# Local attention in blocks of 64 queries, and packed head outputs in both attentions of a decoder kernel

## The chip, the cores and the metric

One NeuronCore of a Trainium2 chip runs the whole kernel as one program. The engines are named as in the profile: PE (TensorE matmul), PEld (its weight load), DVE (VectorE), ACT (ScalarE), POOL (GpSimd) and SP (SyncE, which issues most DMAs). The metric is the device time of one execution in microseconds (us); lower is better.

## What is computed

The reference is a two-layer decoder on x of 8 x 512 x 256 with a context of 8 x 1601 x 256. Only the first two of its six sublayers matter here. Local attention (16 heads of 16, a window of 32 keys to either side, a slope on the distance):

```python
q = (x @ Wq.T), k = (x @ Wk.T), v = (x @ Wv.T)          # heads of 16
scores = q . k / sqrt(16) + slopes * (pos_q - pos_k)
scores = where(|pos_q - pos_k| <= 32, scores, -inf)
x = layernorm(x + (softmax(scores) @ v) @ Wo.T)
```

Cross attention is the same on 1601 context rows, without slope or window and with biases:

```python
x = layernorm(x + (softmax(q . k / sqrt(16)) @ v) @ Wo.T + bo)
```

A mixture of experts, a memory layer, a second cross attention and a quantized feed-forward layer follow and are not touched.

## The kernel before

The program runs its sublayers one after the other, each in its own block with barriers between: `project_split` (q and k of local attention, each split into three bf16 parts that together carry the f32 value), `window_attention`, `project_split` again, `project_context`, `cross_attention`, and then the untouched ones.

`window_attention` goes over 8 batches, 4 groups of 4 heads in each (a unit: 32 in all) and 4 tiles of 128 queries in each unit (an item: 128 in all). A tile of 128 queries sees 192 keys. The operands `kq` and `qq` hold on their partitions 96 rows of split parts (six products of parts, `KPART` and `QPART`) and 15 more rows: three for the parts of the row maximum and twelve for the slope. Per item PE does `first_scores` (L606 and L608: queries as weights, 192 keys moving, then the mask added by a matmul with the identity, for 4 heads), from which DVE takes the row maximum (L770). A unit's maxima are split into three bf16 parts (L786 to L790), turned by PE into rows (`rows_pe`, L648, 16 transposes a unit in two steps of 8) and copied by ACT into `qq` (L654). Then `second_scores` (L622 and L624: keys as weights, 128 queries moving, in a part of 128 keys and one of 64, with the maximum already subtracted, and mask matmuls) fill two banks, ACT takes two exponentials (L706), and `times_v` (L636) multiplies with the values, four heads beside one another in four column tiles of 32, 16 of 32 rows for the values and the rest for ones, so that a row also gives the sum of the probabilities.

The order on PE is written out: for each item second scores, the values product of the item before, the first scores of the item two units on, then the steps of `plan`: the next batch's values (`v_pe`, L587), the row transposes, and the closing of the batch before (`Tail`: four `out` and four `turn`). `out` (L339) multiplies the scaled outputs `oT` with `woP`, one term for each of the four head groups, half of whose rows are zero. `turn` (L343) transposes the normalised tokens. All these steps share the bank `misc` and wait until it is freed. `over_batches` runs batch 0, a loop of three rounds of two batches, and batch 7.

Scaling (`Tail.pool_scale`) is done by POOL once a batch: the sums `den` are moved by 4 DMAs, DVE inverts them, POOL stores the inverse to DRAM, loads it spread over the partitions by 4 DMAs, and multiplies all of `oT` (L413). `Tail.pool` then waits for the variances, keeps the new tokens and stores their transpose. SP issues for a unit 12 loads of q and k parts and a load of zeros, each after the second scores of the same group of the batch before; with the first group it also loads the next batch's x (`xw`, L573), used by `v_pe`.

`cross_attention` uses the same `Tail` with its own bank ring; its order is unrolled, with first scores in halves of 801 and 800 keys, second scores of 512 queries, and outputs in the first units of the next batch. It already turns the maxima of a unit by one transpose, and SP places the rows by three DMAs.

Of the kernel before, what the change touches and what calls it, by code (L numbers as in the profile page):

```python
# [11 lines left out]
BF16 = mybir.dt.bfloat16  # L12
# [4 lines left out]
P = 128  # L17
# [14 lines left out]
KPART = (0, 0, 1, 1, 0, 2)  # L32
QPART = (0, 1, 0, 1, 2, 0)
# [220 lines left out]
class Tail:  # L254
# [9 lines left out]
    def __init__(self, nc, ctx, g, sem, mem, d, bo, xT_out, heads=None, terms=None, factor=1.0, row=None,  # L264
# [4 lines left out]
        self.terms = terms or (lambda par, k: [(self.oT[:, par, h, k * P:(k + 1) * P], self.woP[:, h, :])  # L269
                                               for h in range(HG)])  # L270
        if heads:
            self.woP = mem.sb("woP", [P, HG, D])
# [3 lines left out]
            self.spread = mem.sb("spread", [P, HG * S])  # L276
# [42 lines left out]
    def load(self, sp):  # L319
        if self.heads:  # L320
            sp.dma_start(self.woP[:, :, :], self.d[self.heads + "_WoP"].rearrange("(c p) n -> p c n", p=P)).then_inc(self.c_loaded, 16)
# [73 lines left out]
    def pool_scale(self, pool, b, par):  # L395
# [69 lines left out]
def window_attention(nc, g, d, q_parts, k_parts, xT_out):  # L465

    ITEMS = HG * QT
    SCORED = 2

    at_item = {0: [("v", 0)], 3: [("v", 1)], 4: [("v", 2)], 7: [("v", 3)], 8: [("v", 4)],
               9: [("out", 0)], 10: [("out", 1)], 11: [("out", 2)], 12: [("out", 3)],
               14: [("turn", 0), ("turn", 1)], 15: [("turn", 2), ("turn", 3)]}
    ROWS_AT = (1, 2)  # L480
    INVERT_AT = 3
    NORMALIZE_AT = 13
    AHEAD = SHIFTED + 2
    in_first = SHIFTED + 2 * HG
    per_batch = in_first + len(TAIL_STEPS)

    def plan(b):

        first, last = isinstance(b, int) and b == 0, isinstance(b, int) and b == B - 1
        n = AHEAD if first else AHEAD + in_first + (b - 1) * per_batch  # L490
        out, i = [], 0
        for k in range(ITEMS):
            row = [step for step in at_item.get(k, []) if (not last if step[0] == "v" else not first)]
            if k % QT in ROWS_AT and not (last and k // QT == HG - 1):
                row.append(("rows", ROWS_AT.index(k % QT)))
# [2509 lines left out]
```

## Time and profile before

| | us |
|---|---|
| median of 3 runs (4004.85 to 4010.38) | 4007.77 |
| the profiled execution | 4004.07 |
| its span, first to last instruction | 4002.4 |
| local attention, first DMA issue to its last store's issue (77.4 to 652.3) | 575 |
| its main loop (117 to 607) | 490 |
| cross attention's loop (1024 to 2290) | 1266 |

The table's stretches are read from the timeline by the first and last instruction of each stage. PE is busy 84% of the span, DVE 56%, ACT 46%, POOL 11%. A matmul's recorded time holds its latency too, so that neighbours overlap; what a group of matmuls costs is read from the start of its first to the start of the next group's first.

### The profile page before, as it was taken

What the parts mean: (1) busy time and instruction counts of PE and PEld (TensorE: products, weight loads), DVE (VectorE), ACT (ScalarE), POOL (GpSimd) and SP (SyncE); (2) the same over time, 40 slices, a digit from 0 to 9 for tenths busy, and PEclk for the clock granted to TensorE, in tenths of its full rate; (3) what the DMA queues carried; (4) which work ended last, traced back from release to release, by engine and by line L of the source; (5) the groups of instructions that cost most, each with busy time, mean ns of one, the idle gap of its engine ahead of it and who ended that gap; (6) DMA issues with size and microseconds to landing.
All of it is one profiled execution on the core that took longest, in us unless ns stands there. A gap on an engine that the chain in (4) does not pass through costs nothing. (4 is left out here: it accounts for less than half of the span.)

```text
span 4002.4 us, 54773 instructions
## 1 busy us (share of the span) xinstructions
PE 3343.4 (84%) x19386; PEld 1787.0 (45%) x19386; DVE 2261.2 (56%) x3582; ACT 1833.7 (46%) x3319; POOL 440.9 (11%) x470
## 2 busy tenths in 40 slices
PE   6999995596999999999999945699954799999754
PEld 3667662263233333333333324366632466666512
DVE  6433342364878787777878601244446656665275
ACT  4545442340576766766667621122221334443256
POOL 0011111002001101001010024300032000000001
PEclk8999997797899999999999976899976899999985
DMA  7534333755344635445353134111124111111011
GB/s 221 128 81 93 80 63 114 265 183 118 46 58 63 97 59 81 69 74 81 47 73 53 28 111 184 58 46 45 47 80 142 42 39 59 62 44 39 21 50 42
DMA packets 281985, 328.59 MB, mean 82 GB/s; under 512 B 82697, under 2 KB 235922, under 8 KB 279428
## 3 DMA queue, kind: packets, MB, share of 16 engines
q1 hardware_dynamic: 267652, 282.16, 30.5%
q0 software_dynamic: 14080, 43.01, 3.9%
q8 instruction: 164, 2.69, 0.3%
q14 instruction: 89, 0.73, 0.1%
HBM read 222.05 MB, written 101.75 MB: 81 GB/s over the span
## 5 line engine op out<-in xcount | busy, mean ns | idle before, releaser
L1429 DVE TENSOR_REDUCE xa_half_max<-xa_pA 128x1 f32<-128x801 f32 (+1 forms) x1024 | 973.5, 986 | 258.9 <-PE xa_pA L1318 215.2
L1407 ACT ACTIVATE xa_probs<-xa_pB 128x512 f32<-128x512 f32 (+1 forms) x1664 | 887.6, 600 | 409.9 <-PE xa_pB L1328 407.0
L1318 PE MATMUL xa_pA<-xa_kx,xa_qx 96*128 96x512 bf16 (+2 forms) x2048 | 539.3, 346 | 67.0 <-DVE xa_half_max L1429 36.4
L1328 PE MATMUL xa_pB<-xa_qx,xa_kx 99*128 99x512 bf16 (+1 forms) x1664 | 558.0, 382 | 4.8 <-ACT xa_probs L1407 4.8
L1342 PE MATMUL xa_pO<-xa_probs,xa_v 128*32 128x512 f32 (+1 forms) x3328 | 443.9, 604 | 4.4
L1318 PEld LDWEIGHTS xa_pA<-xa_kx,xa_qx 96*128 96x128 bf16 x2048 | 150.2, 98 | 582.5 <-DVE xa_half_max L1429 415.7
L1328 PEld LDWEIGHTS xa_pB<-xa_qx,xa_kx 99*128 99x128 bf16 (+1 forms) x1664 | 164.4, 99 | 229.5 <-ACT xa_probs L1407 102.4
L770 DVE TENSOR_REDUCE wa_negmax<-wa_pA 128x4 f32<-128x768 f32 x128 | 122.2, 957 | 243.4 <-PE wa_pA L608 240.7
L1762 PE MATMUL et_p<-ek_w,et_xT 128*128 x568 | 257.6, 596 | 1.2 <-ACT et_xT L1800 1.1
L2190 PE MATMUL mx_pS<-mx_cn,mx_pT 128*128 128x256 f32 (+1 forms) x832 | 191.0, 387 | 13.8 <-ACT mx_probs L2312 13.8
L2170 PE MATMUL mx_pS<-mx_cT,mx_qk 128*128 128x512 f32 (+1 forms) x512 | 183.2, 510 | 7.0 <-ACT mx_qk L2259 7.0
L1800 ACT ACTIVATE et_xT<-et_px 128x256 f32<-128x256 f32 x71 | 27.2, 383 | 340.5 <-PE et_px L1754 340.5
L2190 PEld LDWEIGHTS mx_pS<-mx_cn,mx_pT 128*128 128x128 f32 (+1 forms) x832 | 159.5, 194 | 45.6 <-ACT mx_probs L2312 23.0
L706 ACT ACTIVATE wa_probs<-wa_pB 128x512 f32<-128x512 f32 (+1 forms) x256 | 142.0, 591 | 70.8 <-PE wa_pB L624 69.3
L1762 PEld LDWEIGHTS et_p<-ek_w,et_xT 128*128 128x128 f32 x568 | 108.5, 191 | 108.6 <-issue 105.1
L622 PE MATMUL wa_pB<-wa_qq,wa_kq 111*128 111x128 bf16 (+1 forms) x1024 | 149.1, 224 | 6.6 <-issue 6.6
L1823 DVE TENSOR_TENSOR et_h<-et_p,ek_b 128x512 f32<-128x512 f32 x71 | 49.1, 691 | 183.7 <-PE et_p L1762 183.7
L624 PE MATMUL wa_pB<-identb,wa_mask 128*128 128x128 bf16 (+1 forms) x1024 | 147.2, 221 | 0.0
L2170 PEld LDWEIGHTS mx_pS<-mx_cT,mx_qk 128*128 128x128 f32 x512 | 90.6, 189 | 108.9 <-issue 108.4
L991 PE MATMUL pc_acc<-pc_cT,pc_wk 128*128 128x404 f32 x256 | 98.8, 534 | 48.4 <-DVE pc_rest L1104 35.3
L1778 PE MATMUL et_py<-ek_w,et_hT 128*128 x568 | 134.5, 380 | 0.8 <-DVE et_y L1836 0.8
L2505 DVE TENSOR_REDUCE mx_negmax<-mx_pS 128x1 f32<-128x1601 f32 x32 | 58.4, 1825 | 124.0 <-PE mx_pS L2170 123.3
(322 smaller groups left out, 4933.7 us busy)
## 6 DMA issues: line engine op xcount, KB each, us to landing
xa_kx<-kx_parts SPq DMA_DIRECT2D x192, 200.1 KB, 7.7
kx_parts<-pc_parts SPq DMA_DIRECT2D x64, 303.0 KB, 3.2
wa_kq<-k_parts SPq DMA_DIRECT2D x192, 72.0 KB
mx_cT<-in_cT SPq DMA_DIRECT2D x8, 1601.0 KB
vx<-pc_vs SPq DMA_DIRECT2D x50, 256.0 KB
wa_qq<-q_parts SPq DMA_DIRECT2D x192, 64.0 KB
xa_qx<-qx_parts SPq DMA_DIRECT2D x192, 64.0 KB, 8.2
xa_v_raw<-vx SPq DMA_DIRECT2D x32, 384.0 KB
```

The costliest lines, as they stand in the source:

```text
L622: pe.matmul(out, kq[0:ROWS, hg, j, qt * P + lo:qt * P + hi], qq[0:ROWS, hg, j, qt * P:(qt + 1) * P], start=True, stop=False)
L624: mm = pe.matmul(out, mask[:, edge_of(qt), lo:hi], g.identb[:, :], start=False, stop=True)
L706: act.activation(probs[0:m, k % 2, i, :], pB[i][0:m, :], ACT.Exp).then_inc(exped, 1)
L1318: mm = pe.matmul(pA[h][:, at - lo:at - lo + w], qx[0:SPLIT, hg, j, qt * P:(qt + 1) * P], kx[0:SPLIT, hg, j, at:at + w], start=True, stop=True)
L1328: pe.matmul(bank(what)[0:m, :], kx[0:ROWS_B, hg, j, kt * P:kt * P + m], qx[0:ROWS_B, hg, j, :], start=True, stop=True).then_inc(scored, 1)
L1342: mm = pe.matmul(pO[j * VT:(j + 1) * VT, :], v[0:m, u % HG, kt, j, :], probs[0:m, slot_of(u, kt, j), :], start=(kt == 0), stop=(kt == KT - ...
L1407: act.activation(probs[0:m, slot_of(u, kt, j), :], bank(("second", u, kt, j))[0:m, :], ACT.Exp).then_inc(exped, 1)
L1429: dve.tensor_reduce(half_max[:, tile, h:h + 1], pA[h][:, 0:HALF[h + 1] - HALF[h]], AX.X, ALU.max, negate=True).then_inc(half_maxed, 1)
L1762: mm = pe.matmul(p[j % 2][:, :], xT[:, j % 2, c, :], w[:, bass.ds(e, 1), c, :].rearrange("p a h -> p (a h)"), start=(c == 0), stop=(c == K ...
L1778: mm = pe.matmul(py[:, 0:D], hT[:, j % 2, c, :], w2[:, bass.ds(e, 1), c, :].rearrange("p a n -> p (a n)"), start=(c == 0), stop=(c == HC - 1))
L2170: mm = pe.matmul(pS[:, at:at + w], qk[:, c, q * P:(q + 1) * P], cT[:, b % 2, c, at:at + w], start=(c == 0), stop=(c == KC - 1))
L2190: mm = pe.matmul(pO, pT[0:m, kt, :], cn[0:m, unit // QT % 2, kt, :], start=(kt == 0), stop=(kt == KT - 1))
```

## The change

The change writes `window_attention` anew, keeps its name and place, and alters `Tail`.

- Each tile of 128 queries is worked as two windows of 64 queries with 128 keys each. `first_scores` begins with one mask matmul of 512 columns for all four heads, then eight matmuls, each with 64 queries as weights and 128 keys moving, the two windows going to the lower and the upper half of the output partitions; the maximum's rows and three slope rows' places are reordered so that first scores use 108 rows. `second_scores` is one mask matmul of 512 columns, then eight with 128 keys as weights and 64 queries moving, into one bank; ACT takes one exponential. `times_v` does eight products of 128 keys and 64 queries, each started and stopped by itself.
- The values get extra tiles, shifted by 64 tokens, by two DMAs a batch (`shift_v`).
- The maxima of a unit become rows by one transpose, a copy on ACT, and three DMAs of SP (`place_rows`), which are in SP's order between the key loads and the query loads of a unit four ahead; the next batch's x and the shift follow these in the first and the third unit of a batch.
- `kq` and `qq` have 8 slots instead of 4. Three banks `pB` are used in turn by second scores, rows, values and closing steps; `pA` has three banks, `pO` two. The order is unrolled for all 32 units, with no loop on any engine.
- Turns of a batch come one batch later; POOL does scale (b-1), store (b-2), keep (b-1).
- `Tail`, in both attentions: eight DMAs move the 16 useful rows of each head from `oT` into `oc`, two tiles of 128 rows; the inverse is spread by eight DMAs, POOL multiplies half as many elements, and `out` has two terms instead of four.

```diff
-        self.terms = terms or (lambda par, k: [(self.oT[:, par, h, k * P:(k + 1) * P], self.woP[:, h, :])
-                                               for h in range(HG)])
+        self.terms = terms or (lambda par, k: [(self.oc[:, c, k * P:(k + 1) * P], self.wo[:, c, :])
+                                               for c in range(KC)])
...
+        for a in range(2):
+            for j in range(HPG):
+                at = a * (P // 2) + j * DK
+                pool.dma_start(self.oc[at:at + DK, :, :],
+                               self.oT[j * VT:j * VT + DK, par, :, :].rearrange("p (c a) t -> p a c t", a=2)[:, a, :, :])\
+                    .then_inc(self.oc_moved, 16)
         pool.wait_ge(self.inv_ready, b + 1)
...
-        for j in range(HPG):
-            pool.dma_start(self.spread[j * VT:(j + 1) * VT, :], self.inv_dram[j:j + 1, :].to_broadcast([VT, HG * S]))\
-                .then_inc(self.inv_spread, 16)
-        pool.wait_ge(self.inv_spread, b * (16 * HPG) + 16 * HPG)
-        o = self.oT[:, par, :, :].rearrange("p h t -> p (h t)")
-        pool.tensor_tensor(o, o, self.spread[:, :], ALU.mult).then_inc(self.o_scaled, 1)
+        for a in range(2):
+            for j in range(HPG):
+                at = a * (P // 2) + j * DK
+                row = self.inv_dram[j:j + 1, :].rearrange("j (c a t) -> j a c t", a=2, t=S)[:, a, :, :]
+                pool.dma_start(self.spread[at:at + DK, :, :], row.to_broadcast([DK, KC, S])).then_inc(self.inv_spread, 16)
+        pool.wait_ge(self.oc_moved, b * (32 * HPG) + 32 * HPG)
+        pool.wait_ge(self.inv_spread, b * (32 * HPG) + 32 * HPG)
+        pool.tensor_tensor(self.oc[:, :, :], self.oc[:, :, :], self.spread[:, :, :], ALU.mult).then_inc(self.o_scaled, 1)
...
+    v_at = {4: 0, 5: 1, 6: 2, 7: 3, 8: 4}
+    out_at = {10: 0, 11: 1, 12: 2, 13: 3}
+    turn_at = {0: 0, 1: 1, 2: 2, 3: 3}
+    ROWS_AT, INVERT_AT, NORMALIZE_AT = 1, 4, 15
...
+            def place_rows(u):
+                sp.wait_ge(rows_copied, u + 1)
+                for i in range(MAXR):
+                    sp.dma_start(qq[SCORE_ROWS + i:SCORE_ROWS + i + 1, u % SLOTS, :, :].rearrange("a j (q t) -> a (j q) t", t=P),
+                                 max_rows[i * HPG * QT:(i + 1) * HPG * QT, u % 2, :]).then_inc(rows_set, 16)
+
+            def shift_v(b):
+
+                sp.wait_ge(v_copied, (b + 1) * VTILES)
+                after(sp, pv_done, (b - 1) * ITEMS)
+                sp.dma_start(v[0:HALFQ, b % 2, 1:2 * QT:2, :, :], v[HALFQ:P, b % 2, 0:2 * QT:2, :, :]).then_inc(v_shifted, 16)
+                sp.dma_start(v[HALFQ:P, b % 2, 1:2 * QT:2, :, :], v[0:HALFQ, b % 2, 2:2 * QT + 1:2, :, :]).then_inc(v_shifted, 16)
...
+            for u in range(U):
+                b, hg = u // HG, u % HG
+                if u + HG < U:
+                    load_keys(u + HG)
+                if u + 1 < U:
+                    place_rows(u + 1)
+                if u + HG < U:
+                    load_queries(u + HG)
+                if hg == 0 and b + 1 < B:
+                    load_x(b + 1)
+                if hg == 2 and b + 1 < B:
+                    shift_v(b + 1)
...
+            pe.matmul(to[:, :, :], g.identb[:, :], mask[:, 0, edge_of(qt), :, :], start=True, stop=False, skip_group_check=True)
             for j in range(HPG):
-                out = pA[qt % 2][:, j // 2, j % 2 * WIN:(j % 2 + 1) * WIN]
-                pe.matmul(out, qq[0:ROWS, hg, j, qt * P:(qt + 1) * P], kq[0:ROWS, hg, j, qt * P:qt * P + WIN],
-                          start=True, stop=False)
-                mm = pe.matmul(out, g.identb[:, :], mask[:, edge_of(qt), :], start=False, stop=True)
+                for w, queries, keys in windows(qt):
+                    mm = pe.matmul(to[w * HALFQ:(w + 1) * HALFQ, j, :], qq[0:SCORE_ROWS, sl, j, queries],
+                                   kq[0:SCORE_ROWS, sl, j, keys], start=False, stop=True, skip_group_check=True)
             mm.then_inc(first_scored, 1)
...
+            pe.matmul(bank(what)[:, :], g.identb[:, :], mask[:, 1, edge_of(qt), :, :], start=True, stop=False, skip_group_check=True)
+            for j in range(HPG):
+                for w, queries, keys in windows(qt):
+                    mm = pe.matmul(to[:, j, w, :], kq[0:ALL_ROWS, sl, j, keys], qq[0:ALL_ROWS, sl, j, queries],
+                                   start=False, stop=True, skip_group_check=True)
+            mm.then_inc(scored, 1)
...
+            for w, queries, keys in windows(qt):
                 for j in range(HPG):
-                    mm = pe.matmul(pO[j * VT:(j + 1) * VT, qt * P:(qt + 1) * P],
-                                   v[0:m, par, qt + i, hg * HPG + j, :], probs[0:m, k % 2, i, j * P:(j + 1) * P],
-                                   start=(i == 0), stop=(i == 1), skip_group_check=True)
+                    mm = pe.matmul(pO[u % ORING][j * VT:(j + 1) * VT, queries], v[:, b % 2, 2 * qt + w, hg * HPG + j, :],
+                                   probs[:, n % 2, j, w, :], start=True, stop=True, skip_group_check=True)
             mm.then_inc(pv_done, 1)
```

## Rows read from the trace of the kernel before

**Rows 1.** Busy time by stage: us, then PE, PEld, DVE, ACT, POOL; clock, DMA, GB/s.

```profile
117.00:607.00 490.00, 458.02 (x5952) 337.97 (x5949) 192.53 (x403) 246.36 (x410) 82.62 (x90) 0.98 0.37 83
610.00:663.00 53.00, 12.13 (x40) 7.99 (x40) 6.61 (x18) 1.66 (x5) 12.48 (x14) 0.61 0.15 41
1024.00:2290.00 1266.00, 1236.02 (x7068) 416.74 (x7066) 1000.18 (x1320) 872.60 (x1690) 112.39 (x150) 1.00 0.45 64
```

**Rows 2.** Waits of PE, 117 to 607: us in total, times, longest.

```profile
PE wa_pB L622 <- issue: 6.6, 2, 3.3
```

**Rows 3.** Timeline of PE, 331 to 337.5: start, us, operation, count [idle before].

```profile
331.56 1.97 PE L339 MATMUL wa_misc<-wa_woP,wa_oT 128*128 128x256 f32 x8 [0.71 <-POOL wa_oT L413]
334.24 0.61 PE L648 MATMUL wa_misc<-identb,wa_max_parts 128*3 128x128 bf16 x8 [0.72 <-DVE wa_y L375]
334.78 0.23 PE L622 MATMUL wa_pB<-wa_qq,wa_kq 111*128 111x128 bf16 x1
334.85 0.22 PE L624 MATMUL wa_pB<-identb,wa_mask 128*128 128x128 bf16 x1
...
335.20 0.22 PE L624 MATMUL wa_pB<-identb,wa_mask 128*128 128x128 bf16 x1
335.35 0.24 PE L622 MATMUL wa_pB<-wa_qq,wa_kq 111*64 111x128 bf16 x1
...
335.93 0.78 PE L636 MATMUL wa_pO<-wa_probs,wa_v 128*32 128x128 f32 x16
336.64 0.26 PE L606 MATMUL wa_pA<-wa_kq,wa_qq 111*128 111x192 bf16 x1
...
337.33 0.41 PE L339 MATMUL wa_misc<-wa_woP,wa_oT 128*128 128x256 f32 x1
```

**Rows 4.** Weight loads by line and shape, 100 to 700: busy, mean ns | idle before.

```profile
L622 PEld LDWEIGHTS wa_pB<-wa_qq,wa_kq 111*64 111x64 bf16 x512 | 53.6, 110 | 13.7 <-issue 0.2
...
L622 PEld LDWEIGHTS wa_pB<-wa_qq,wa_kq 111*128 111x128 bf16 x512 | 48.4, 98 | 19.6 <-issue 10.9 <-ACT wa_probs L706 0.4
...
L648 PEld LDWEIGHTS wa_misc<-identb,wa_max_parts 128*3 128x3 bf16 x512 | 27.7, 85 | 30.6 <-issue 16.5 <-DVE wa_y L375 8.4 <-ACT wa_xt L354 4.3
```

**Rows 5.** Timeline of PE in cross attention, 1213 to 1216.

```profile
1213.78 0.51 PE L1318 MATMUL xa_pA<-xa_kx,xa_qx 96*128 96x512 bf16 x2
1214.13 0.59 PE L1328 MATMUL xa_pB<-xa_qx,xa_kx 99*128 99x512 bf16 x2
```

**Rows 6.** Timeline of PE at a loop edge of local attention, 292 to 298.

```profile
296.73 0.29 PE L622 MATMUL wa_pB<-wa_qq,wa_kq 111*128 111x128 bf16 x1 [3.32 <-issue]
...
297.13 0.31 PE L622 MATMUL wa_pB<-wa_qq,wa_kq 111*128 111x128 bf16 x1
```

**Rows 7.** Timelines of SP, PE and DVE at the start of local attention.

```profile
106.75 0.43 SPq L576 DMA_DIRECT2D x_tokens<-in_x  x1
...
117.45 0.22 PE L622 MATMUL wa_pB<-wa_qq,wa_kq 111*128 111x128 bf16 x1
...
122.03 0.18 DVE L786 CAST wa_max_parts<-wa_negmax 128x16 bf16<-128x16 f32 x1 [3.32 <-DMA x_tokens<-in_x]
```

**Rows 8.** DMA landings in us: line L573 (wa_xw), then issues with KB and median.

```profile
DMA to landing us min/median/max: 4.3/5.1/9.4
...
xa_kx<-kx_parts SPq DMA_DIRECT2D x192, 200.1 KB, 7.7
...
wa_den<-wa_oT POOLq DMA_DIRECT2D x32, 8.0 KB, 1.8
```

**Rows 9.** Timeline of POOL while the last batch of local attention is closed.

```profile
609.83 0.81 POOL L445 DMA_DIRECT2D xT<-wa_xt  x1 [3.76 <-ACT wa_xt L354]
613.79 1.95 POOL L400 DMA_DIRECT2D wa_den<-wa_oT  x4 [3.15 <-DMA xT<-wa_xt]
...
628.14 4.49 POOL L413 TENSOR_TENSOR wa_oT<-wa_oT,wa_spread 128x2048 f32<-128x2048 f32 x1 [5.29 <-DMA wa_spread<-wa_inv_dram]
```

**Rows 10.** Timeline of PE while the last batch of cross attention is closed.

```profile
2349.25 8.81 PE L339 MATMUL xa_pB<-xa_woP,xa_oT 128*128 128x256 f32 x32 [20.25 <-POOL xa_oT L413]
```

More of the change, by code:

```diff
@@ L487, in plan @@
[L487 to L495, printed above, removed]
-            numbered = []
-            for step in row:
-                i += 1
-                numbered.append((step, n + i))
-            out.append(numbered)
-        return out
@@ L503, in number_of @@
-    def number_of(b, step, items=range(ITEMS)):
-        return [n for k in items for s, n in plan(b)[k] if s == step][0]
-    def later(b, hg, k):
-        return b + (hg + k) // HG, (hg + k) % HG
-    def exists(b):
-        return not (isinstance(b, int) and b >= B)
-    after_last = AHEAD + in_first + (B - 2) * per_batch + 2 * (HG - 1) + len(TAIL_STEPS)
+    HALFQ = P // 2
+    U, ITEMS = B * HG, HG * QT
+    SLOTS, RING, ARING, ORING = 2 * HG, 3, 3, 2
+    VTILES = QT + 1
+    PARTS = MAXR * HPG * QT
@@ new lines, in window_attention, with use @@
+    closes = [("out", q) for q in range(QT)] + [("turn", q) for q in range(QT)]
+    last_closes = [(B - 2, step) for step in closes[QT:]] + [(B - 1, step) for step in closes]
+    last_use, number = [], {}
+    def use(what):
+        number[what] = len(last_use)
+        last_use.append(what)
+    for s in range(VTILES):
+        use(("v", 0, s))
+    use(("rows", 0))
+    for u in range(U):
+        for qt in range(QT):
+            use(("second", u, qt))
+            for step in steps_at(u, qt):
+                use(step)
@@ new lines, in rows_pe, with rows_act @@
+        def rows_pe(pe, u):
+            pe.wait_ge(parts_ready, u + 1)
+            wait_bank(pe, ("rows", u))
+            pe.transpose(bank(("rows", u))[:, :].bitcast(BF16)[0:PARTS, 0:P],
+                         max_parts[:, :, :].rearrange("p i k -> p (i k)"), g.identb[:, :]).then_inc(rows_turned, 1)
+        def rows_act(act, u):
+            act.wait_ge(rows_turned, u + 1)
+            after(act, rows_set, (u - 1) * (16 * MAXR))
+            act.activation(max_rows[:, u % 2, :], bank(("rows", u))[:, :].bitcast(BF16)[0:PARTS, 0:P], ACT.Copy)\
+               .then_inc(rows_copied, 1)
@@ new lines, in _ @@
+            act.wait_ge(sides_ready, 1)
+            for h in range(H):
+                act.activation(qq[fixed, h // HPG, h % HPG, :], pos_q[fixed, :], ACT.Copy, scale=side[fixed, 0, h:h + 1])\
+                   .then_inc(qq_const, 1)
+            act.wait_ge(ones_set, 1)
+            for s in range(VTILES):
+                v_act(act, 0, s)
+            rows_act(act, 0)
+            for u in range(U):
+                for qt in range(QT):
+                    n = u * QT + qt
+                    act.wait_ge(scored, n + 1)
+                    after(act, pv_done, n - 1)
+                    act.activation(probs[:, n % 2, :, :, :].rearrange("p j w t -> p (j w t)"), bank(("second", u, qt))[:, :],
+                                   ACT.Exp).then_inc(exped, 1)
+                    if qt == 0 and u >= 1:
+                        copy_o(u - 1)
+                    for step in steps_at(u, qt):
@@ L733, in _ @@
             made = sem("made")
-            ready = sem("ready")
             count = [0]
```

497 lines of the change are left out of this document (249 added, 248 removed).

## The prediction

> **What bounds the kernel now.** I read first the busy time by stage: local attention's main loop, from its first to its last second scores, lasts 490 us, and PE works in 458 of them while ACT works 246 and DVE 193; the closing of its last batch (610 to 663) is a chain with PE at 12 of 53; cross attention's loop (1024 to 2290) has PE at 1236 of 1266 [rows 1]. So in both loops time is what PE issues, one instruction after another, and what ACT and DVE save is worth nothing by itself. Next the waits of PE in local attention: small; the largest single ones are two loop edges ("issue"), 6.6 us together [rows 2]. Then the timeline of one item of 128 queries, to price PE's pieces by the distance from one piece's first start to the next piece's [rows 3]: second scores 334.78 to 335.93, 1.15 us; values product 335.93 to 336.64, 0.71; first scores 336.64 to 337.33, 0.69. Sum 2.55 us, times 128 items 326 us of the 490. The rest is 62 row transposes of 8 (0.61 each), 28 output steps (1.97 each), the values of the next batch, the turns, and 17 us of waits.
>
> **PE, item by item.** All of it lies on the path.
> Second scores: 16 matmuls of 128 columns become one mask matmul of 512 and eight of 64. Columns cost 0.437 ns: 512 and 289 of them (801) take 0.35 us from 1213.78 to 1214.13 [rows 5]. So the mask is 0.22 us. An eight-fold step of 64 columns costs 28 ns each if only the columns count; no row shows such a matmul. The nearest are 128-column ones with a full weight load, 58 ns apart (six steps from 334.85 to 335.20) [rows 3]; a load as long as a recorded one, 98 ns, would be the worst. Loads of 3 columns last 85 ns and of 128 columns 98 [rows 4], so 125 columns more cost 13 ns and most of a load is latency that is hidden in a stream: I take 35 ns. A change of column tile costs about 0.09 us (335.35 comes 0.15 after 335.20, where 0.06 is the step). Second scores: 0.22 + 0.28 + 0.09 = 0.60 us; bounds 0.54 (28 ns), 0.78 (58) and 1.10 (98).
> Values product: 16 passes as before, each with half the columns. Four column tiles overlap (16 passes of 128 f32 columns in 0.71). If passes, not columns, set it, it stays 0.71; if columns, 0.41 with the change of tile. I take 0.52.
> First scores: one mask matmul, 0.22; two tile changes, 0.18 to 0.24; eight of 128 columns on alternating halves, 28 ns apart if the halves overlap as the quarters do in the values product, 58 if not. 0.69 to 0.92; I take 0.75.
> Item: 1.87 us for 2.55, times 128: 87 us less (bounds: 1.64, 116 less; 2.41, 18 less; with 98 ns loads 2.73, 23 more).
> The Trainium skill, TensorEngine Tiling (Array Packing), section Performance Considerations, speaks against this edit: each matmul has some 60 cycles of overhead, and a dimension that is already small should not be cut further. If that overhead, an estimated 25 ns by that page, came on top of the columns of the 24 small matmuls, the item would be back near 2.4 us; the trace has no matmul so small, so no run here yet shows it. The same page says that column tiling disables the fast weight load; here the rows agree in direction, the load of 64 columns lasting 110 ns and that of 128 lasting 98 [rows 4].
>
> **The other edits in the loop.** Rows: 16 transposes of a unit (two times 0.61 [rows 3]) become one; about 0.15 with its tile change; 31 units times 1.07 is 33 us less. Outputs: two terms instead of four, 0.98 less each, 28 in the loop: 27 us less. Three ring banks replace the one bank that outputs, turns, values and rows share, and the loop is written out: I take the 17 us of waits as gone (bounds 10 and 25; after a loop edge PE's clock is also low, the same matmuls 0.10 apart [rows 6]). ACT loses one exponential of two and long copies, DVE a third of each maximum; both have slack, so zero. They would not bind at 1.87 us an item either: before the change DVE spends 193/128 = 1.5 us an item and ACT 246/128 = 1.9, and both lose work [rows 1].
>
> **Waits that it adds.** (a) The values of the next batch need its x. Before, SP issued that load a batch ahead; now it is issued in the batch's first unit, behind place_rows (which waits for ACT's copy after item 1) and six query loads. Row transpose ends some 4.9 us into that unit, ACT 0.3, three issues 1.9, six loads 2.8 (an issue holds SP 0.43 us [rows 7], and the short scattered ones are taken at 0.6): x issued at about 10, landed 4.3 to 5.1 us later [rows 8], at 15. PE asks for it after item 4, at about 11.5. PE stands some 3.6 us, with exponentials, outputs and everything behind it, 7 times: 25 us (bounds 10 to 35). (b) Rows now travel by SP's queue: transposed at 4.9, copied 5.3, issued 7.2, landed about 2 us later (a small transfer lands in 1.8 [rows 8]) against second scores of the next unit at 9.7 to 11.8. Marginal: 8 us in all (0 to 20). (c) The scaled outputs: POOL issues 21 DMAs instead of 9 a batch (0.49 each, 1.95 for four [rows 9]), but multiplies half the elements. By my count they are ready 27 to 30 us into the batch and asked for at 28: 4 us in all (0 to 20). (d) In the first batch DVE splits unit 1's maxima only after x_tokens has landed; before, that load was issued at 106.75 and the split began at 122.03, late by 3.3 [rows 7]. It is now issued behind 50 loads, the shift of the values and the rows, near 109, and 15 us to land as before: unit 1 begins near 130 and 8 us are lost beyond before. (e) After each stand of over 3 us the clock is low for a while, as at the loop edge: 10 us in all. Sum 55 us (20 to 90).
> Loop: -87 -33 -27 -17 +55 = -109 us.
>
> **Ahead of and behind the loop.** Constants: 16 of 32 products move from DVE to ACT, the mask cast lies beside; first scores near 100; rows of unit 0 land near 111 behind the loads, against the first second scores at 117.45 [rows 7]: 6 us less (2 to 8). Closing of the last batch: POOL scaled only after its store of batch 6 had been issued (609.83) and landed (den issued at 613.79); now it scales first: 4 less. The chain from 613.79 to the end of the product (628.14 plus 4.49) [rows 9] grows by some 1.2 us (eight packing DMAs of 0.49 stand ahead of the inverse's store, most of them beside the wait for it) and by 1.96 (four more spread DMAs), and shrinks by 2.25 of the 4.49 and some 2 of the landing, with half the bytes: 1 less. Four outputs without the shared bank 5 less, turns 1 less: 11 us (5 to 14).
>
> **Cross attention.** 28 outputs at 0.98 in a loop where PE hardly waits [rows 1]: 27 us less; its last batch 2 less, since after the first output DVE sets the pace (32 passes take 8.81 us [rows 10]). 29 us (17 to 33). What would take its cover away: PE's neighbours DVE (1000 of 1266) and ACT (873) have room.
>
> Sum: -109 -6 -11 -29 = -155. The profiled execution took 4004.07 us (span 4002.4 and 1.7 around it), 3.7 below the median 4007.77, so 3849 by the profiled one, which I forecast.
>
> **Rivals.**
> A. Small matmuls keep their distance of 58 ns whatever their columns. For: no row shows a shorter distance between bf16 matmuls with their own loads. Against: 13 ns for 125 columns of a load. The item is 2.41; the loop gets 69 us back, of which the stands (a) and (b) give up 17, as PE asks later: 3901.
> B. Slower than before: the rows' landing takes the place of PE. A unit cannot be shorter than 7.2 us (rows copied and issued) plus the landing L. In the forecast a unit is 11.8 us with its stands; the whole gain of 155 us is gone when it is 16.6, from L = 9.4 us. At L = 10, 32 units of 17.2 are 550 us against 378: 4021. For: cross attention's loads, on the same queue, land in 7.7 us [rows 8], and here key loads and, once a batch, the 1 MB shift of values lie ahead. Against: DMA is at 0.37 in this loop [rows 1], and a longer unit empties the queue.
> C. Halves overlap fully and the stands are small (20 us): item 1.64: 3849 - 29 - 35 = 3785.
> D. The stands are double (outputs late in every batch, clock low for longer): 3904.
> E. Packing does not help cross attention, as PE's time moves into waits for maxima: 3876, inside the forecast's own range.
>
> **How the numbers follow.** Forecast with E (3815 to 3880) 0.5; A 0.2; D 0.1; C 0.13; B 0.06; no difference 0.01. The range 3780 to 3935 takes in forecast, A, D and most of C and leaves out B, a 98 ns load (3849 + 110 less shorter stands) and the best case. A measurement of this kernel can tell about 0.2% (8 us) from no change. Faster 0.93, same 0.01, slower 0.06.
>
> **What would show it.** Starts of the eight 64-column matmuls 35 ns apart (28: C, 58: A); first scores in about 0.75; one PE wait per batch for wa_xw of 3 to 4 us at the first value step; L of the row placement; PE waits for oc; output steps 1.0 in both attentions; cross attention's loop some 27 us shorter. I am wrong if PE's pieces are not shorter, or if PE's idle time in the loop exceeds 90 us.

## The result and the profile after

The changed kernel takes 3869.93 us (median; 3867.99 to 3876.83), the kernel before 4008.58 us in the same session: ratio 0.9658, 95% interval 0.9642 to 0.9675. That is 139 us less, where 155 were forecast, and inside the range. The profiled execution took 3870.66 us, with a span of 3868.9.

Where the 133.5 us of the two spans went, by the first starts of the stages' instructions: local attention up to the next stage's first matmul 105 us (670.55 before, 565.43 after; 126 forecast, head and closing included), cross attention 27.4 us (below; 29 forecast). Within local attention: the first second scores start at 113.8 instead of 117.45 (3.7 less; 6 forecast), the loop lasts 400.5 us instead of 490 (89.5 less; 109 forecast), and the closing from there to the next stage's first matmul takes 51 us instead of 63.5 (12.5 less; 11 forecast). So what is to be explained is 20 us in the loop.

The loop by stretches, in the changed kernel (columns as in [rows 1]):

```profile
114.00:176.00 62.00, 33.41 (x544) 22.11 (x550) 15.06 (x40) 13.89 (x28) 0.00 (x0) 0.75 0.56 137
...
300.00:362.00 62.00, 49.84 (x778) 34.03 (x787) 27.01 (x65) 21.33 (x45) 20.96 (x32) 0.91 0.58 139
...
sum 401.00, PE 288.89 PEld 196.42 DVE 159.12 ACT 121.21 POOL 107.46; mean PE 41.27 PEld 28.06 DVE 22.73 ACT 17.32 POOL 15.35
```

PE, busy in 458 of 490 us before, is busy in 289 of 401, and the granted clock of these stretches is 0.75 to 0.91, where it was 0.94 to 1.00. PE has become much faster and now stands. (This trace lacks some matmul records, 17 of the 128 second-score masks among them, so its busy time is a little low.) What it stands for, in the loop:

```profile
PE wa_pB L698 <- DMA wa_qq<-wa_max_rows: 41.5, 14, 7.6
PE wa_pB L662 <- DMA wa_xw<-in_xT: 28.0, 7, 5.6
PE wa_pB L721 <- DVEq L852: 19.3, 1, 19.3
...
PE wa_pB L341 <- POOL wa_oc L423: 6.5, 2, 5.7
```

Second scores wait for the placed rows, the first value step of each batch for its x, the transpose of unit 1's rows for VectorE (which waits for x_tokens), the outputs for the scaled heads: 95 us together. One item of 128 queries at the full clock, from one mask of the second scores to what follows the item:

```profile
302.11 0.39 PE L698 MATMUL wa_pB<-wa_mask,identb 128*128 128x512 bf16 x1
302.33 0.40 PE L701 MATMUL wa_pB<-wa_qq,wa_kq 111*128 111x64 bf16 x8
302.66 0.43 PE L714 MATMUL wa_pO<-wa_probs,wa_v 128*32 128x64 f32 x16
303.02 0.39 PE L685 MATMUL wa_pA<-wa_mask,identb 128*128 128x512 bf16 x1
303.34 0.41 PE L688 MATMUL wa_pA<-wa_kq,wa_qq 108*64 108x128 bf16 x8
303.69 1.13 PE L662 MATMUL wa_pB<-wa_wvT,wa_xw 128*128 128x256 f32 x4
```

Second scores 0.55 us, values product 0.36, first scores 0.67: 1.58 us for 2.55 [rows 3]. The same pieces behind a stand, in a kernel whose local attention is the changed kernel's own (e4 below):

```profile
293.75 2.07 PE L693 MATMUL wa_pB<-wa_wvT,wa_xw 128*128 128x256 f32 x4 [4.25 <-DMA wa_xw<-in_xT]
295.62 0.63 PE L729 MATMUL wa_pB<-wa_mask,identb 128*128 128x512 bf16 x1
...
298.30 1.76 PE L693 MATMUL wa_pB<-wa_wvT,wa_xw 128*128 128x256 f32 x4
299.99 0.24 PE L752 MATMUL wa_pB<-identb,wa_max_parts 128*48 128x128 bf16 x1
300.16 0.39 PE L729 MATMUL wa_pB<-wa_mask,identb 128*128 128x512 bf16 x1
...
301.74 1.13 PE L693 MATMUL wa_pB<-wa_wvT,wa_xw 128*128 128x256 f32 x4
302.71 0.38 PE L729 MATMUL wa_pB<-wa_mask,identb 128*128 128x512 bf16 x1
```

The item behind the stand takes 2.68 us (295.62 to 298.30) and the next 1.58 (300.16 to 301.74); the value steps take 1.87 and 1.69 us where the next takes 0.97. The granted clock (third column from the end) behind the stand and later, by stretches of e4:

```profile
295.60:298.30 2.70, 2.70 (x35) 1.53 (x33) 0.00 (x0) 0.98 (x2) 2.37 (x5) 0.50 0.29 70
300.10:302.70 2.60, 2.60 (x39) 1.78 (x39) 0.69 (x1) 1.13 (x3) 0.84 (x1) 1.00 0.17 54
```

0.50 and 1.00: the one runs at 1.2 GHz, the other at 2.4. So this stand of 4.25 us costs a further 2.7 us (0.90, 1.10 and 0.72). How many of the masks of the second scores run at the lower level, in the loop of e4 (its line of the groups: busy, mean; and the line's own view: minimum, median, maximum):

```profile
L729 PE MATMUL wa_pB<-wa_mask,identb 128*128 128x512 bf16 x127 | 54.5, 429 | 38.2 <-DMA wa_qq<-wa_max_rows 38.0
...
L729 PE MATMUL wa_pB<-wa_mask,identb x128: 379/390/634, 112.4 to 509.7; 128*128 128x512 bf16 x128
```

The mean stands 39 ns above the median, the lower level 244 ns above it: about 16% of the masks.

How a wait for the rows comes about, at the start of a batch in the changed kernel (timeline, all engines):

```profile
366.24 0.64 SPq L618 DMA_DIRECT2D wa_v<-wa_v  x1
...
366.93 6.03 SPq L593 DMA_DIRECT2D wa_kq<-k_parts  x6
...
370.32 0.24 PE L721 MATMUL wa_pB<-identb,wa_max_parts 128*48 128x128 bf16 x1
...
370.60 0.27 ACT L727 ACTIVATE wa_max_rows<-wa_pB 48x128 bf16<-48x128 bf16 x1 [1.66 <-PE wa_pB L721]
...
373.00 1.84 SPq L610 DMA_DIRECT2D wa_qq<-wa_max_rows  x3
...
376.94 0.61 PE L698 MATMUL wa_pB<-wa_mask,identb 128*128 128x512 bf16 x1 [3.21 <-DMA wa_qq<-wa_max_rows]
```

The rows are copied at 370.87; SP is busy with key loads, slowed by the shift of the values issued ahead of them, until 372.96; three issues last until 374.84; PE goes on at 376.94, 2.1 us later. From the transpose to the landing 6.6 us pass, and in these two items PE has 3.4 us of work. The waits lie in two places. At the first units of seven batches they are 29.7 of the 41.5 us: there SP is late as here, the rows are issued 2.7 to 7.9 us after the transpose and land 1.2 to 2.1 us after the last issue. At the second units they are 11.9 us: there SP issues the rows 0.6 to 1.1 us after the transpose, and they still land later than PE asks, which is 4.0 us after the transpose (3.4 in the first of these batches).

### The profile page after: what moved, and what is told of

Read it like the earlier page. It is cut to its first block and busy times, and to the rows that moved or that the text cites. A ratio compares the mean times of both kernels' runs of the same rounds, so it can differ in the third digit from the quotient of the medians.

```text
span 3868.9 us, 50213 instructions
## 1 busy us (share of the span) xinstructions
PE 3140.4 (81%) x17806; PEld 1616.0 (42%) x17882; DVE 2222.8 (57%) x3565; ACT 1717.3 (44%) x3175; POOL 505.9 (13%) x663
## 5 line engine op out<-in xcount | busy, mean ns | idle before, releaser
L837 DVE TENSOR_REDUCE wa_negmax<-wa_pA 128x4 f32<-128x512 f32 x128 | 88.5, 693 | 199.0 <-PE wa_pA L688 196.5
L786 ACT ACTIVATE wa_probs<-wa_pB 128x512 f32<-128x512 f32 x128 | 76.4, 597 | 146.1 <-PE wa_pB L701 144.6
L2658 POOL TENSOR_TENSOR mx_rstd<-mx_veps,minus_half 128x4 f32<-128x4 f32 x24 | 24.2, 1008 | 728.9 <-DVE mx_veps L2512 728.9
L1394 PEld LDWEIGHTS xa_pO<-xa_probs,xa_v 128*32 128x32 f32 (+1 forms) x3328 | 66.6, 108 | 122.5 <-issue 96.2
```

The costliest lines, as they stand in the source:

```text
L786: act.activation(probs[:, n % 2, :, :, :].rearrange("p j w t -> p (j w t)"), bank(("second", u, qt))[:, :], ACT.Exp).then_inc(exped, 1)
L837: dve.tensor_reduce(negmax[:, u % 2, :, qt], pA[n % ARING][:, :, :], AX.X, ALU.max, negate=True).then_inc(maxed, 1)
L1394: mm = pe.matmul(pO[j * VT:(j + 1) * VT, :], v[0:m, u % HG, kt, j, :], probs[0:m, slot_of(u, kt, j), :], start=(kt == 0), stop=(kt == KT - ...
```

## The experiments

All edits are to the changed kernel, and every kernel was timed against the kernel before on the same chip; so I compare its ratio with 0.9658, and 0.01 of ratio is 40 us. Each ratio has a half-width of about 0.0017, the difference of two 0.0024 (10 us): smaller differences are not told from none.

**e4: packing undone in cross attention.**

```
-        self.terms = ... [(self.oc[:, c, ...], self.wo[:, c, :]) for c in range(KC)]
+        if heads == "L0_xattn":
+            terms = ... [(self.oT[:, par, h, ...], self.woP[:, h, :]) for h in range(HG)]
```

(with the scaling, weights and spread of the kernel before for this stage alone)

> The changed kernel with the packing undone in cross attention alone: four terms of an output step with zero rows in the weights, 9 transfers of GpSimd per batch for 21, the whole outputs multiplied. Theory 'TensorE bounds that loop': 28 output steps of 0.98 us more and about 2 us in the last batch: 28 to 30 us more, about 3899 us, all of it between the first scores of cross attention and its last outputs. Rival 'the maxima set the pace there': output steps take longer, but waits for xa_half_max (16.0 us) shrink by as much: under 10 us more, below 3880 us.

Measured: 0.9739 [0.9721, 0.9757], 32 us slower than the changed kernel by the ratios. The values products of cross attention and the first matmuls of the router behind it (count, duration minimum/median/maximum, first and last start), in the kernel before,

```profile
L1342 PE MATMUL xa_pO<-xa_probs,xa_v x3328: 589/593/618, 1029.2 to 2328.4; 128*32 128x512 f32 x180, 65*32 65x512 f32 x16
...
L1577 PE MATMUL er_lg<-er_wg,ek_w x128: 361/361/381, 2390.8 to 2417.9; 128*128 128x8 f32 x128
```

in the changed kernel,

```profile
L1394 PE MATMUL xa_pO<-xa_probs,xa_v x3328: 589/593/618, 923.0 to 2198.5; 128*32 128x512 f32 x180, 65*32 65x512 f32 x16
...
L1629 PE MATMUL er_lg<-er_wg,ek_w x128: 360/361/381, 2257.2 to 2284.3; 128*128 128x8 f32 x128
```

and in e4:

```profile
L1425 PE MATMUL xa_pO<-xa_probs,xa_v x3328: 589/593/752, 917.1 to 2216.9; 128*32 128x512 f32 x180, 65*32 65x512 f32 x16
...
L1660 PE MATMUL er_lg<-er_wg,ek_w x128: 361/361/381, 2279.4 to 2306.5; 128*128 128x8 f32 x128
```

From first product to router: 1361.6, 1334.2 and 1362.3 us. Packing is worth 27.4 to 28.1 us there; PE's waits for xa_half_max are 16.0 us in 42 waits both with and without it. The theory of the forecast holds and rival E falls.

**e6: first scores ahead of the values product.**

```
+                    if u + AHEAD < U:
+                        first_scores(pe, u + AHEAD, qt)
                     if qt >= 1:
                         times_v(pe, u, qt - 1)
...
-                    if u + AHEAD < U:
-                        first_scores(pe, u + AHEAD, qt)
```

> The changed kernel with one edit: in every item the first scores come ahead of the values product, not behind it. Theory 'order inside an item is free while TensorE is the bound': the exponential (0.6 us) is two pieces old either way, the maxima have slack; within 8 us of 3870. Rival 'the order matters': VectorE gets its maxima 0.36 us later or earlier and TensorE waits at the transpose of the rows or at the values product by up to 0.3 us an item: up to 35 us either way.

Measured: 0.9660 [0.9642, 0.9677], no difference. The order of these two pieces, which the kernel before had too [rows 3], is free here: the waits for the rows, x and x_tokens are 49.9, 29.5 and 18.8 us, about as in the changed kernel.

**e1: x loaded a batch earlier.**

```
-                if hg == 0 and b + 1 < B:
-                    load_x(b + 1)
+                if hg == 3 and b + 2 < B:
+                    load_x(b + 2)
```

(and load_x(1) ahead of the loop)

> The changed kernel with one edit: the x of the next batch but one is loaded at the end of a batch (its slot has been free for a batch), so it no longer lands after TensorE asks for it. In the changed kernel TensorE stood 28.0 us in 7 waits for wa_xw, 4.0 us each. Theory 'late turn on the SyncE queue': these waits vanish and with them the low clock after each (an item after the stand takes 2.7 us where a warm one takes 1.58, about 2 us per stand): 28 + 14 = 42 us less, so about 3828 us. Rival 'the queue itself paces the units': SyncE issues about 35 us of transfers in a batch of 49 us; what x gives up comes back as longer waits for the placed rows: 10 us less or nothing, 3860 to 3870, and the waits for wa_qq grow from 41.5 to over 60 us.

Measured: 0.9612 [0.9596, 0.9628], 18 us faster. Of PE's waits in its loop the first is now

```profile
PE wa_pB L699 <- DMA wa_qq<-wa_max_rows: 51.5, 20, 7.7
...
```

None for wa_xw is left of the 28 us, and 10 us more are lost to the rows. The gain lies between the two theories: the stands are not independent. Most of what comes back lies at the second units of the batches, 17.8 us for 11.9. One of them (timelines of SP and PE):

```profile
228.12 1.79 SPq L610 DMA_DIRECT2D wa_qq<-wa_max_rows  x3
...
234.17 0.61 PE L699 MATMUL wa_pB<-wa_mask,identb 128*128 128x512 bf16 x1 [2.68 <-DMA wa_qq<-wa_max_rows]
```

PE asks here as late after the transpose as in the changed kernel, 4.0 us (it was at 227.45), so no cover is lost; but the rows land 4.3 us after their last issue. At six of these seven units it is 4.0 to 4.9 us, where the changed kernel has 2.0 to 2.7 at five. What differs ahead of them on the queue is x itself: its 576 KB are now issued just before the key loads and the rows (at 222.68), where they stood behind them. That x's data hold the rows up is likely and not shown. Nor did the low clock go with the stands for x, as the first theory had it: the granted clock over the loop is 0.84 here and 0.85 in the changed kernel.

**e2: rows ahead of the key loads.**

```
+                if u + 1 < U:
+                    place_rows(u + 1)
                 if u + HG < U:
                     load_keys(u + HG)
-                if u + 1 < U:
-                    place_rows(u + 1)
```

> The changed kernel with one edit: in each unit SyncE issues the three row placements ahead of the six key loads, not behind them. TensorE stood 41.5 us in 14 waits for wa_qq, some 4 us at the first unit of each batch (the shift of the values and key loads of 6 to 7 us are ahead of the rows on the queue) and some 1 to 2 us at the second. Theory 'behind the key loads on the queue': the 4 us waits go, 7 times 4 and 2 us of low clock after each, 42 us less, about 3828 us, and the wait for wa_xw stays. Rival 'the transfers themselves are slow behind the 1 MB shift': the rows are issued earlier but land at about the same time; 0 to 10 us less, 3860 to 3870.

Measured: 0.9707 [0.9689, 0.9726], 20 us slower. Neither theory had that.

```profile
PE wa_pB L661 <- DMA wa_xw<-in_xT: 43.6, 7, 8.1
PE wa_pB L697 <- DMA wa_qq<-wa_max_rows: 42.4, 15, 7.9
```

The rows' waits are as before the edit: they are now issued right behind the shift, and their three issues take up to 5.33 us there (1.8 at best elsewhere). And x, which stands behind all of it, is issued later: 43.6 us instead of 28.0. The edit moved two things at once; what it settles is only that key loads alone did not hold the rows up.

**f1: the shift on ScalarE's queue.**

```
-                sp.dma_start(v[0:HALFQ, ...], v[HALFQ:P, ...]).then_inc(v_shifted, 16)
+                act.dma_start(v[0:HALFQ, ...], v[HALFQ:P, ...]).then_inc(v_shifted, 16)
```

(both halves, right behind ACT's last copy of the values)

> The changed kernel with one edit: the shift of the values (two transfers of 512 KB per batch) is issued on ScalarE's queue, right behind its last copy of the values, and no longer by SyncE ahead of key loads and row placements. With the rows put ahead of the key loads but behind the shift, TensorE's waits for wa_qq had stayed (42.4 against 41.5 us). Theory 'the rows stand behind the shift on the queue': the wait at the first unit of each batch, 3 to 8 us, 29 us in all, goes, and 1 to 2 us of low clock with each: 30 to 40 us less than the changed kernel, about 3835 us, with under 20 us left in waits for wa_qq. Rival 'the shift's data fill the transfer engines, whichever queue issues it': the waits stay at about 40 us and the time within 8 us of 3870.

Measured: 0.9685 [0.9669, 0.9702], 11 us slower, just beyond what can be told; waits for wa_qq 57.5 us in 19 waits. At a batch's first unit the waits go, as the first theory has it: 4.1 us for 29.7. But 29.7 us are new at its fourth unit, whose rows are placed in the third, where the shift is now issued just ahead of them, and those at its second unit grow to 23.5. So the first theory has the place right and the gain wrong; the rival, that the two meet whichever queue issues them, agrees with the sum, which is above its 40 us. The Trainium skill, DMA: Bandwidth & Descriptors, section Issuing engines are not separate DMA queues, states the same: transfers of every issuing engine run on the same 16 DMA engines and interleave there. By that rule another queue alone does not help the rows.

**h2: six of eight shifts left out** (the odd value tiles of batches 2 to 7 are stale, which is the part of the computation left out).

```
-                if hg == 2 and b + 1 < B:
+                if hg == 2 and b == 0:
                     shift_v(b + 1)
```

> The changed kernel with the shift of the values left out for batches 2 to 7 (six of eight; their odd value tiles are those of batches 0 and 1, so this part of the computation is left out); everything else stays. Putting the rows ahead of the key loads, or the shift on another queue, had taken none of TensorE's 40 us in waits for wa_qq away. Theory 'the shift's 1 MB occupies the transfer engines that the rows need': the waits of 3 to 4 us at the first unit of batches 2 to 7 go, 6 times 3.7, and 2 to 3 us of low clock with each: 35 to 40 us less, about 3833 us, wa_qq near 20 us. Rival 'the placement is too long for two items by itself' (copy 0.3, issues 1.8, landing 2.3 us against some 3.3 us of items): waits of 1 to 3 us stay at these units, as they are at the second unit of a batch, where no shift is near: 10 to 20 us less, about 3855 us.

Measured: 0.9597 [0.9581, 0.9613], 24 us faster, between the theories. Waits for wa_qq are still 34.3 us in 12 waits: those at a batch's first unit fall to 1.2 us or none where the shift is left out, and those at its second rise from about 1 to about 4. One of these, with no shift near (timeline, all engines):

```profile
365.15 2.78 SPq L593 DMA_DIRECT2D wa_kq<-k_parts  x6
...
366.14 0.24 PE L721 MATMUL wa_pB<-identb,wa_max_parts 128*48 128x128 bf16 x1
...
366.53 0.26 ACT L727 ACTIVATE wa_max_rows<-wa_pB 48x128 bf16<-48x128 bf16 x1
...
367.41 4.03 POOL L408 DMA_DIRECT2D wa_oc<-wa_oT  x8
...
367.97 1.77 SPq L610 DMA_DIRECT2D wa_qq<-wa_max_rows  x3
...
374.22 0.61 PE L698 MATMUL wa_pB<-wa_mask,identb 128*128 128x512 bf16 x1 [4.04 <-DMA wa_qq<-wa_max_rows]
```

SP is behind by 1.2 us only, but the rows, issued by 369.74 right behind six key loads, land 4.5 us later. From the transpose, 8.1 us. The placement is too long for two items with the shift and without it. The larger part of the gain is elsewhere: the waits for x, which stands behind the shift on SP's queue, fall from 28.0 us to 14.8.

The key loads alone need not be the reason for the late landing: at the seven first units of the changed kernel the rows stand right behind six key loads too (drawn out by the shift) and land in 1.2 to 2.1 us. Here GpSimd issues the eight moves of the packed heads, 64 KB each, at the same time. These alone need not be it either: at four second units of the changed kernel they run beside rows whose key loads were through 0.9 us or more before, and the rows land in 2.0 to 2.7 us (in e4 once in 3.8). Where both meet, at four second units here and one of the changed kernel, it is 4.2 to 5.8 us. No run took them apart.

**f4: rows turned behind item 0, one item earlier.**

```
-    ROWS_AT, INVERT_AT, NORMALIZE_AT = 1, 4, 15
+    ROWS_AT, INVERT_AT, NORMALIZE_AT = 0, 4, 15
```

> The changed kernel with one edit: the rows of the next unit turned behind item 0 of a unit, not item 1. Theory 'the latency of the placement' (copy 0.3, three issues 1.8, landing 2.3 us against two items of 1.6 us): each of the 14 and more waits for wa_qq shrinks by up to 1.6 us: 15 to 25 us less, about 3850 us. Rival 'SyncE is late anyway': at the first unit of a batch SyncE is still issuing key loads behind the shift when the rows are ready, so those waits stay, and only the others shrink: 0 to 8 us less, about 3865 us.

Measured: 0.9627 [0.9611, 0.9643], 12 us faster. Its first waits:

```profile
PE wa_pB L721 <- DVEq L852: 24.8, 6, 21.3
PE wa_pB L698 <- DMA wa_qq<-wa_max_rows: 24.4, 9, 6.3
...
```

One item of 1.6 us takes 17 us of the 41.5 away, and five waits of 14. The split of the maxima, which could have been late, costs 3.5 us (24.8 less the 21.3 at the start). By the time alone, 12 us with some 10 of uncertainty, the two theories are not told apart. By the waits it is the dose that the theory of latency asks for: those at the second units fall from 11.9 us to 4.0, and those at the first, which the rival had unchanged, from 29.7 to 20.4, 1.3 each, though SP is late there as before (rows issued 2.9 to 8.3 us after the transpose). The waits for x fall too, from 28.0 to 20.5.

**e3: VectorE's wait for x_tokens moved to the second batch.**

```
-            dve.wait_ge(x_loaded, 16)
             for u in range(U):
+                if u == HG:
+                    dve.wait_ge(x_loaded, 16)
```

> The changed kernel with one edit: VectorE waits for x_tokens ahead of the second batch, where it is first read, and no longer ahead of unit 1's split; the 4 MB load stays where it is. TensorE stood 19.3 us behind that split. Theory 'the wait alone': 19 us less and some low clock, about 3849 us. Rival 'the load itself': SyncE needs 14 us for the six key loads behind x_tokens (115.9 to 130.0), and the rows of unit 1 stand behind them; they land at 134 to 137, unit 1 begins there and not at 142: 5 to 8 us less, about 3863 us, with a wait for wa_qq of 10 us or more in place of the other.

Measured: 0.9650 [0.9633, 0.9666], not told from the changed kernel by time. In its trace:

```profile
113.92 1.84 SPq L641 DMA_DIRECT2D x_tokens<-in_x  x1
...
115.81 13.84 SPq L593 DMA_DIRECT2D wa_kq<-k_parts  x6
...
118.17 0.31 PE L721 MATMUL wa_pB<-identb,wa_max_parts 128*48 128x128 bf16 x1
...
129.69 1.82 SPq L610 DMA_DIRECT2D wa_qq<-wa_max_rows  x3
...
140.41 0.61 PE L698 MATMUL wa_pB<-wa_mask,identb 128*128 128x512 bf16 x1 [18.05 <-DMA wa_qq<-wa_max_rows]
```

The transpose comes at 118, not at 137, and PE then stands 18.05 us for the rows instead of 19.3 for VectorE. The rival, the 4 MB load itself, is right, and more so than it said: the rows land 8.9 us after their last issue.

**f2, f3: the edits together.** f2 has e1's x, the shift of f1, and x_tokens in eight pieces:

```
-            sp.dma_start(g.x[:, :, :], d["x"]...).then_inc(x_loaded, 16)
+                if hg == 1:
+                    sp.dma_start(g.x[:, b * QT:(b + 1) * QT, :], ...).then_inc(x_loaded, 16)
```

f3 is f2 with the rows behind item 0.

> The changed kernel with three edits together: x of a batch loaded a batch early (it gained 22 us alone), the shift on ScalarE's queue, and x_tokens loaded in eight pieces of 512 KB, each in the second unit of its batch, with VectorE's waits ahead of the outputs that read them. If TensorE's stands are each a matter of order on SyncE's queue, the gains add up: 22 for x, some 30 for the shift, 20 for x_tokens: about 3798 us, main loop near 330 us. Rival 'SyncE's queue paces the units': it issues 35 us of transfers per batch, against 49 us that a batch takes now; a batch can't be much shorter than 40 us then, the loop is 350 us or more, about 3820 to 3840 us, and the waits for wa_qq are above 40 us.

> The three edits together, and the rows of the next unit turned behind item 0 and not behind item 1 of a unit, one item (1.6 us) earlier. Theory 'rows arrive late by a little': what the three edits leave in waits for wa_qq (1 to 3 us at a unit's start in units without outputs or values) shrinks by 1.6 us each: 15 to 25 us less than the three edits alone, near 3780 us. Rival 'the split of the maxima is not ready': VectorE needs about 1.9 us for its five steps behind the last maximum, and TensorE then waits at the transpose in every unit, 31 times 0.5 to 1 us: no gain or up to 20 us more.

Measured: f2 0.9633 [0.9616, 0.9649], 10 us faster, at the edge of what can be told; f3 0.9557 [0.9540, 0.9575], 40 us faster. In f2 no wait for x or x_tokens is left, and the waits for wa_qq are 75.7 us in 22 waits: 34 of the 47 us that the edits took from those two went into the rows. In f3 the longest are:

```profile
PE wa_pB L341 <- POOL wa_oc L423: 24.0, 7, 4.9
PE wa_pB L691 <- DMA wa_qq<-wa_max_rows: 14.8, 4, 5.5
PE wa_pB L714 <- DVEq L853: 12.7, 8, 1.9
```

The one item earlier is worth 30 us on top of f2, more than forecast, where on top of the changed kernel it is worth 12. The next wait is then the one for the scaled heads: GpSimd's chain, hidden in longer batches, is late by 3 to 5 us in six of seven.

**g1, g2: the tail's steps earlier too.** g1 is f3 with INVERT_AT 2 and NORMALIZE_AT 14; g2 is the same with the shift back on SP's queue.

```
-    ROWS_AT, INVERT_AT, NORMALIZE_AT = 0, 4, 15
+    ROWS_AT, INVERT_AT, NORMALIZE_AT = 0, 2, 14
```

> The kernel with x and x_tokens loaded early and in pieces, the shift on ScalarE's queue and the rows turned behind item 0 (3827 us), with two more edits: the reciprocal of the denominators two items earlier and the normalization one item earlier. There TensorE stood 24 us in 7 waits for the scaled outputs (wa_oc) inside the loop and 14.6 us behind VectorE's split, late by the normalization in the last item of a batch. Theory 'the tail's chain is now the latest': both waits go and 2 to 3 us of low clock with each wait of 3 to 5 us: 35 to 50 us less, 3780 to 3790 us. Rival 'the spread's transfers pace it': they land 7.4 us after issue beside the loads, and 21 transfers of 0.5 us are issued; half of the wait stays: 3805 to 3815 us.

> The same as the run before it, with the shift issued by SyncE as in the changed kernel. On ScalarE's queue the shift alone had cost 10 us. Theory 'the shift collides with the rows of the third unit on one queue and with those of the next batch's first on the other, and costs ScalarE 1.3 us': within 10 us of the run before it, faster by up to 10 us. Rival 'SyncE's own queue is the bound by now' (35 us of issues per batch of 45 us): slower by 10 to 20 us, with longer waits for wa_qq.

Measured: g1 0.9516 [0.9500, 0.9532], 3809.91 us, g2 0.9525 [0.9510, 0.9541], 3813.04 us: 57 and 53 us faster than the changed kernel and the same as each other. They are the fastest kernels of this study. In g1's loop (first to last values product 339 us, 399 in the changed kernel) PE still stands:

```profile
PE wa_pB L691 <- DMA wa_qq<-wa_max_rows: 15.8, 7, 5.6
PE wa_pB L341 <- POOL wa_oc L423: 13.8, 4, 4.6
...
PE wa_pB L694 <- DMA wa_qq<-wa_max_rows: 8.5, 2, 4.5
```

10 of the 24 us for wa_oc went, 4.6 of the 12.7 for the split, and the waits for rows rose from 14.8 to 24.3: against f3 the gain is 16 us (0.0041), where the first theory asked for 35 to 50, and the time is the rival's. In g2 the wait for wa_oc is 5.5 us and that for wa_qq 33.8, so which queue carries the shift moves the wait and not the time.

## Why the prediction was right, and where its steps were off

The time fell inside the range and near the forecast, but mis-sized terms of the loop, some 50 us one way and some 70 the other, hid one another: that it came so near is in part luck. One of the prediction's own signs of being wrong came true: PE's idle time in the loop was to stay under 90 us, and its waits there are 95.

**The item was better.** 1.58 us, not 1.87, and below the lower bound of 1.64 too: 37 us in 128 items. Second scores: eight matmuls of 64 columns with their tile change take 0.33 us (302.33 to 302.66), forecast 0.37. The values product takes 0.36, not 0.52: half the columns in half the time of 0.71 [rows 3], so columns set it, not passes. The first scores take 0.67, not 0.75: eight of 128 columns on alternating halves are 0.35 us, some 44 ns each. Rival A (58 ns) falls. The estimate by the Trainium skill, TensorEngine Tiling (Array Packing), section Performance Considerations, of 2.4 us an item, does not hold here either. An overhead per matmul on top of the columns is not seen at 64 columns: of the 0.33 us of second scores' eight, the columns are 0.22 and the forecast's tile change 0.09, which leaves 0.02.

**The stands were double.** Step (b), the rows, failed: 41.5 us for 8. It had second scores asking 4.8 to 6.9 us after the transpose, the cover of an average unit of 11.8 us with its steps and stands, and rows landing 4.3 us after it. Where the waits fall, only two items lie there, with nothing or two turns between them: PE asks 3.4 us after the transpose at a batch's first unit and 4.0 at its second. Of the 1.4 to 3.5 us that the first lacks, the faster items are only 0.6 (two of 0.29). And the rows land after 6.6 to 11.0 us there, as SP is still at the shift and the key loads behind it, which the step left out: h2, without the shift, has 8.7 us left of these 29.7, 5.9 of it in the one batch that kept its shift, and f1 has 4.1. At the second units, 11.9 us, SP is in time and the landing is too long for the cover; f4, one item earlier, leaves 4.0. A landing of over 4 us is seen where key loads just ahead and the packed heads' moves beside meet (h2) and, in e1, behind x; what each of them costs is open. Step (a), x, was right: one wait a batch, 28.0 us for 25, for the reason given; e1 takes it away. Step (d), x_tokens, 19 us beyond before (19.3 less the 0.4 that PE stood for the split there; the 3.3 of [rows 7] was VectorE's wait) for 8: the split began at 136.2, not at 124 (109 and 15), as the load was issued at 114.0 and took 22 us; e3 shows that the load, not the wait, costs it. Step (c) 6.5 for 4, 5.7 of it in one stand, in the loop's last batch. Together 95 for 45, 50 more.

**The low clock was three times its price.** Step (e) had 10 us. By the 16% of the masks in e4, some 20 items took 1.1 us extra, 22 us, and the first two value steps of 7 batches 1.6 extra, 11 us: 33, an estimate from these rows, 23 more. The loop before paid some low clock too, which is not taken off here.

The sum: 381 us forecast for the loop, less 37, plus 50, plus 23, is 417, against 400.5 measured. Of the 16.5 too many, 15 are a term that the forecast misread: it took 17 us of waits as gone, but PE was idle in 32 of the loop's 490 us (busy 458 [rows 1]), and none of the old waits is left: in e4, whose trace has all masks of the second scores, PE's waits behind the first of them are the four new ones alone. That leaves 402, closer than the estimates in it can be trusted. Rival D, the double stands, was right in their size and in the clock; outputs were not late in every batch (6.5 us in two waits), and its time was wrong, since it kept the item of the forecast. C had the item and not the stands.

**The rest held.** Output steps 0.97 us for 1.97; rows transposes 0.17 us; cross attention 27.4 for 29; closing 12.5 for 11; head 3.7 for 6. B did not come: the rows do hold up the first two units of a batch, but at a landing of 1.2 to 2.7 us, once 5.8, not 9.4.

## What to carry over

Price a wait at the place where it falls, and with the durations that the change itself brings: an average unit gave the rows 4.8 to 6.9 us of cover, the two items that really lie there give 3.4, and the queue that carries the rows was busy when they were ready. Waits behind one set of transfers do not add up: in e1, f1 and h2 a load that was moved or left out took its own wait away and let other rows land late, so ask what will stand beside the next transfer before moving one. The step that helped most on top of the others was to start the placement earlier (the transpose, one item: f3 against f2). And an engine that stands pays twice, for the stand and for the low clock behind it.

## What the runs showed that I had not expected

- A stand of 4.25 us of TensorE cost 2.7 us more in the work behind it, at the lower clock level (an item 2.68 us for 1.58).
- Placing 12 KB of rows in three transfers takes 1.8 us to issue at best (up to 5.3 behind the shift) and 1.2 to 8.9 us to land, by what else is under way; issues of key loads behind a large transfer on the queue take 6 to 14 us for six, where six take 2.8 otherwise.
- Moving the shift of the values to another engine's queue changed which unit waits, and not the time (g1 and g2).
- Values products of 64 columns on four column tiles take half the time of those of 128 (0.36 and 0.71 us for 16).
